# Three stretches of a transformer tower re-ordered: the first feed-forward's products, its quantised integers, and the start of the expert layer

## The chip, the cores and the metric

One Trainium2 chip, one NeuronCore. The metric is the device time of one execution of the whole program in microseconds (us). The program runs five compute queues side by side: TensorE (PE, with its weight loads as PEld), VectorE (DVE), ScalarE (ACT), GpSimd (POOL), and the queue that issues the DMAs (SP).

## What is computed

A tower of four blocks, each an attention and a feed-forward, over 4 x 512 tokens of 256 channels, all in float32. The change touches the feed-forward of the first block and the one of the second. Cut to these (`normed` is a LayerNorm without gain):

```python
# first feed-forward, h = h + _L0_ffn_ref(normed(h), ...)
def act_qdq(x):                         # quantise by the largest value of the WHOLE tensor
    scale = maximum(max(abs(x)) / 32767, 1e-12)
    return clip(round(x / scale), -32768, 32767) * scale
x = act_qdq(x)
up   = act_qdq(x @ lpbq_dequant(w_up).T)          # 256 -> 768
gate = act_qdq(x @ lpbq_dequant(w_gate).T)        # 256 -> 768
sig  = fixed_qdq_u16(sigmoid(gate))
gate = act_qdq(gate * sig)
o    = act_qdq(gate * up)
return o @ lpbq_dequant(w_down).T                 # 768 -> 256

# second attention ends with a LayerNorm with gamma and beta;
# expert layer, h = h + _L1_ffn_ref(normed(h), ...)
logits = _normalize(x) @ _normalize(sim_matrix, 0) - sigmoid(gates)   # 16 experts
gated  = relu(logits)
inactive = no expert of a token is above 0
mask   = gated > 0, or for an inactive token the two largest logits (top_k, lower index first)
rw     = softmax(where(mask > 0, gated, -inf))
q, k, v = sum over e of rw[e] * (x @ proj[e])     # 16 experts x 64, for q, k and v
... causal attention of one head of 64, then a product with o_proj, weighted by rw
```

Every `act_qdq` needs the largest absolute value of its whole tensor before the first integer can be made, so the feed-forward falls into passes.

## The kernel before

The program is a row of stages. A stage is one block of code for each engine; all engines meet at its end, and at its start POOL clears the semaphores of the stage before last. Within a stage the engines are ordered by semaphores alone, and each engine executes its list strictly in order. The tokens are cut into B = 4 batches of T = 512 (TPB = 4 tiles of 128 rows); channels into CT = 2 tiles; the 768 inner channels into FT = 6 tiles.

**First feed-forward** (`quantised_ffn`), three stages:

- `f0u`: DVE normalises and rounds the tokens of a batch (lines 1548, 1515, 1516), PE turns them (L1602), ACT copies them out (L1575), and PE makes the products with the gate and the up weights by turns (L1617), one of 512 columns each, 48 in all, through six PSUM banks. ACT copies a gate product to `G` (L1587), and takes sign and absolute value of an up product to `Us` and `U` (L1589, L1590). DVE takes the largest value of each (L1563). At the very end POOL reduces both maxima over the partitions (L1535).
- `f0q`: two passes over 12 parts of 1024 columns. The first makes the gate's integers `Gi` (DVE L1687, ACT L1733, POOL L1658 for parts 10 and 11), the sigmoid (ACT L1738), its integers (DVE L1701), the absolute values (ACT L1742) and their product with its maximum (DVE L1706). While it runs POOL makes the integers of the up values, parts 0 to 7 (L1661); parts 8 to 10 are made by ACT behind the first pass (L1746) and part 11 by DVE in the second (L1719). Then POOL reduces the maximum (L1670), and the second pass rounds (ACT L1752) and multiplies by the up integers (DVE L1722).
- `f0d`: for each batch of 4 tiles, 3072 columns wide, ACT makes integers (L1812), DVE puts the signs on in three operations (L1779, L1781, L1789), PE multiplies by the down weights (L1823) and DVE adds to `h` (L1802).

**Expert layer** (`mixture`, stage `m_r`). Its weights are loaded by SP during the second attention's twelfth of sixteen steps (`mixture_weights.load`). At the stage's start POOL spreads the rows `gates`, `gamma` and `beta` over the partitions (L2047, L1845); DVE finishes the attention's LayerNorm for batch 0 (L2350 to L2372); POOL adds `beta` and adds the result to `h` (L2054, L2057); only then DVE takes the statistics of `h` (L2350), normalises (L2359), PE turns the rows (L1952), multiplies by the similarity matrix (L2102), and DVE makes the routing weights (`route`). For the two largest logits `route` compares all 16 x 16 pairs of experts: four operations and a sum over 1024 columns (L2400, L2428). ACT sums the squares of the normalised rows for `_normalize` (`lengths`, L2259, L2270). Then PE runs twelve groups of products a batch (`project`, L2113, 8 matmul records each, two groups ahead of DVE), and DVE weights and sums each (L2450, L2457). The routing of batch b + 1 is spread over groups 7 to 10 of batch b.

## Time and profile before

| | us |
|---|---|
| median of three runs | 2184.5 |
| lowest and highest run | 2177.6 and 2192.65 |
| the profiled execution | 2185.97 |
| its span on the core | 2184.2 |

Engine busy time in the span: PE 1831.7 us (84%), DVE 1468.7 (67%), ACT 858.5 (39%), POOL 305.9 (14%); the mean granted clock of PE is 0.926 of its full speed. PE is the busiest engine, but the work is a row of stages, and PE stands in some of them. To read the kernel one takes one stage at a time: who works in it, and what ends the waits.

### The profile page before, as it was taken

The numbers are of one execution on the slowest core, as the hardware profiler recorded it, in microseconds if no ns is written. First come the engines' busy times: TensorE is split into PE (matmuls) and PEld (weight loads), VectorE is DVE, ScalarE is ACT, GpSimd is POOL, SyncE is SP. The second block draws the span as 40 slices with busy tenths as digits, with TensorE's granted clock in tenths as the row PEclk, the third lists the DMA queues.
The fourth block names the chain that finished last, engine by engine and source line by source line (L and its number), as shares of the span: only waits on it lengthen the run. The fifth ranks groups of instructions, "written<-read, shape, count | busy, mean of one in ns | idle before, by whom it ended". The sixth has DMA issues, their size and how long they took to land. (4 is left out here: it accounts for less than half of the span.)

```text
span 2184.2 us, 24516 instructions
## 1 busy us (share of the span) xinstructions
PE 1831.7 (84%) x8480; PEld 1011.8 (46%) x8548; DVE 1468.7 (67%) x2767; ACT 858.5 (39%) x1517; POOL 305.9 (14%) x361
## 2 busy tenths in 40 slices
PE   7779989792288999948899988978868898899797
PEld 6534445341262333324445565646634454444365
DVE  5477777447858777539777457678857666399715
ACT  1245445356516666721221113411136455522332
POOL 3001112005101111210000000000003345200200
PEclk9889999896698999969999999989988999899899
DMA  6143221000013222200000010000014232000000
GB/s 221 39 92 73 52 66 30 1 0 0 10 52 104 73 70 55 93 15 0 1 1 0 1 44 1 0 20 1 1 50 105 78 88 78 1 0 0 1 10 29
DMA packets 88863, 85.04 MB, mean 39 GB/s; under 512 B 13717, under 2 KB 83875, under 8 KB 88484
## 3 DMA queue, kind: packets, MB, share of 16 engines
q1 hardware_dynamic: 88740, 83.46, 13.8%
q8 instruction: 69, 1.13, 0.2%
q14 instruction: 54, 0.44, 0.1%
HBM read 62.44 MB, written 20.97 MB: 38 GB/s over the span
## 5 line engine op out<-in xcount | busy, mean ns | idle before, releaser
L1233 ACT ACTIVATE a_pt<-a_ps 128x512 f32<-128x512 f32 (+1 forms) x608 | 327.1, 579 | 266.9 <-PE a_ps L661 133.2
L966 DVE TENSOR_REDUCE a_nmf<-a_ps 128x2 f32<-128x1024 f32 (+2 forms) x224 | 253.6, 1145 | 82.4 <-PE a_ps L644 41.3
L644 PE MATMUL a_ps<-a_ks_,a_qs 96*128 96x512 bf16 (+3 forms) x768 | 252.6, 341 | 46.1 <-DVE a_nmf L966 12.8
L661 PE MATMUL a_ps<-a_qs,a_ks_ 128*128 128x512 bf16 (+3 forms) x711 | 227.9, 327 | 3.6 <-POOL a_qs L1283 1.9
L2113 PE MATMUL m_r_ps<-m_wq,m_r_xfb 128*128 128x512 f32 x384 | 179.3, 614 | 3.4 <-DVE m_r_prod L2450 3.4
L682 PE MATMUL a_ps<-a_pt,a_vsb 128*32 128x512 f32 (+3 forms) x1536 | 164.3, 500 | 7.5 <-POOL a_pt L1290 4.4
L1283 POOL COPY a_qs<-a_mrow 32x2048 bf16<-32x2048 bf16 x48 | 91.5, 1906 | 533.9 <-ACT a_mrow L1171 533.8
L661 PEld LDWEIGHTS a_ps<-a_qs,a_ks_ 128*128 128x128 bf16 x768 | 74.9, 98 | 179.4 <-ACT a_pt L1233 83.0
L956 DVE CUSTOM_DVE_ANT_0 a_ps<-a_ps,a_maskb 128x128 f32<-128x128 f32 (+3 forms) x256 | 118.8, 520 | 37.0 <-PE a_ps L644 28.5
L644 PEld LDWEIGHTS a_ps<-a_ks_,a_qs 96*128 96x128 bf16 x768 | 74.5, 99 | 120.1 <-DVE a_nmf L966 42.7
L3202 PE MATMUL i_s_ps<-i_s_xfb,i_wx 128*128 128x512 f32 x256 | 116.0, 596 | 0.0
L549 PE MATMUL a_ps<-a_xfb,a_wqk 128*128 128x512 f32 x192 | 102.6, 674 | 15.7 <-DVE a_wks L1047 5.8
L2113 PEld LDWEIGHTS m_r_ps<-m_wq,m_r_xfb 128*128 128x128 f32 x384 | 72.4, 196 | 85.6 <-issue 78.5
L1823 PE MATMUL f0d_ps<-f_down,f_U 128*128 128x256 f32 x192 | 43.1, 388 | 78.0 <-DVE f_U L1789 78.0
L2450 DVE TENSOR_TENSOR m_r_prod<-m_r_ps,m_r_rwb 128x1024 f32<-128x1024 f32 x48 | 58.6, 1221 | 49.5 <-PE m_r_ps L2113 48.9
L664 PE MATMUL a_ps<-a_maskt,identb 128*128 128x512 bf16 (+3 forms) x256 | 76.2, 300 | 6.5 <-POOL a_qs L1283 5.2
L1823 PEld LDWEIGHTS f0d_ps<-f_down,f_U 128*128 128x128 f32 x192 | 37.4, 196 | 84.1 <-DVE f_U L1789 78.8
L852 DVE SCALAR_TENSOR_TENSOR a_rb<-a_ps,a_bqk,a_hib 128x512 f32<-128x512 f32 x48 | 35.8, 750 | 59.6 <-ACT a_hib L1149 47.9
L3202 PEld LDWEIGHTS i_s_ps<-i_s_xfb,i_wx 128*128 128x128 f32 x256 | 49.1, 192 | 51.3 <-issue 46.8
L1290 POOL TENSOR_SCALAR_AFFINE_SELECT a_pt<-a_pt 128x256 f32<-128x256 f32 x128 | 53.1, 421 | 109.1 <-ACT a_pt L1233 108.7
L549 PEld LDWEIGHTS a_ps<-a_xfb,a_wqk 128*128 128x128 f32 x192 | 38.8, 216 | 61.0 <-issue 42.9
L3381 PE MATMUL i_f_ps<-i_w,i_f_hid 128*128 128x256 f32 x256 | 57.7, 387 | 2.7 <-DVE h L3509 2.7
(485 smaller groups left out, 3527.0 us busy)
## 6 DMA issues: line engine op xcount, KB each, us to landing
a_qs<-a_scratch SPq DMA_DIRECT2D x288, 64.0 KB, 2.9
a_ks_<-a_scratch SPq DMA_DIRECT2D x288, 64.0 KB, 3.0
a_scratch<-a_hib SPq DMA_DIRECT2D x48, 128.0 KB, 1.8
a_scratch<-a_midb SPq DMA_DIRECT2D x48, 128.0 KB, 1.8
a_scratch<-a_lob SPq DMA_DIRECT2D x48, 128.0 KB, 1.7
tok_x1b<-in_xT SPq DMA_DIRECT2D x2, 2048.0 KB, 9.5
m_wq<-in_m_wqkv SPq DMA_DIRECT2D x1, 3072.0 KB
tok_x0b<-in_xT SPq DMA_DIRECT2D x4, 512.0 KB, 6.2
```

The costliest lines, as they stand in the source:

```text
L549: mm = nc.tensor.matmul(s.ps[:, bank, :], w.wqk[:, i * 2 * C + m * P:i * 2 * C + (m + 1) * P], xf[:, i * T:(i + 1) * T], start=i == 0, sto ...
L644: mm = nc.tensor.matmul(s.ps[:, bank, o:o + W], qs[x.g][0:R, j * T + t * P:j * T + (t + 1) * P], ks[x.g][0:R, j * T:j * T + W], start=True ...
L661: mm = nc.tensor.matmul(s.ps[:, bank, o:o + W], ks[x.g][:, j * T + kt * P:j * T + (kt + 1) * P], qs[x.g][:, j * T + q0:(j + 1) * T], start ...
L664: mm = nc.tensor.matmul(s.ps[:, bank, o:o + W], c.identb[:, :], maskt[x.bp][:, kt * T + q0:(kt + 1) * T], start=False, stop=kt > 0)
L682: mm = nc.tensor.matmul(s.ps[32 * j:32 * j + 32, 7, q0:T], vs[x.par][:, (kt * GH + j) * 32:(kt * GH + j + 1) * 32], pt[kt % 2][:, j * T + ...
L956: one = nc.vector.tensor_tensor_reduce(scores, scores, m, 1.0, -3e38, ALU.add, ALU.max, nm[x.par][:, first + jj:first + jj + 1])
L966: nc.vector.tensor_reduce(nm[x.par][:, first:first + n_], scores, AX.X, ALU.max).then_inc(s["mx"], 1)
L1233: nc.scalar.activation(to, copy_rows(s.ps[:, bank, 0:heads * (T - q0)], T - q0), ACT.Exp).then_inc(s["ex"], 1)
L1283: nc.gpsimd.tensor_copy(copy_rows(qs[x.g][96:P, :], T), mrow[x.par][96:P, None, :].to_broadcast([32, GH, T])).then_inc(s["rp"], 1)
L1823: mm = nc.tensor.matmul(s.ps[:, t % 4, 0:C], ob[b % 2][:, i * T + j * P:i * T + (j + 1) * P], w.down[:, i * C:(i + 1) * C], start=i == 0, ...
L2113: mm = nc.tensor.matmul(s.ps[:, 4 + 2 * (n % 2) + u, :], xf[b % 2][:, i * T + j * P:i * T + (j + 1) * P], wq[:, i * 3 * EH + q * EH + u * ...
L3202: mm = nc.tensor.matmul(s.ps[:, 2 * b + m, :], wx[:, f * C + m * P:f * C + (m + 1) * P], xf[b][:, f * T:(f + 1) * T], start=m == 0 and f = ...
```

## The change

Three groups of edits.

1. `f0u` and `f0q`. All 24 up products come first, then all 24 gate products. The turned tokens keep a buffer for each batch (`xfb` is twice as large). The up maximum is reduced by POOL in the middle of the stage, DVE makes its scale two gate products later, and ACT makes the up integers, one part behind each gate product from the seventh to the eighteenth. In `f0q` POOL has no elementwise work left, only the two reductions; DVE no longer computes the up scale there; of the gate's integers ACT makes parts 5, 8 and 11 and DVE the other nine.
2. `f0d`. Batch 0 goes tile by tile: ACT, signs and product in four cuts of 128 tokens, and PE starts on each.
3. Expert layer. The rows `gamma` and `beta` are loaded with the expert weights, and POOL spreads them and `gates` at the end of the second attention's stage. For batch 0 DVE adds `beta` and adds to `h` itself. The row length comes from the variance: ACT takes a second root of it, in place of four squared sums and a root. The sigmoid of `gates` is made of an exponential and a reciprocal. The two largest logits are found one after the other, by a maximum, a comparison, and a descending index against ties, all on 64 columns.

The core of the diff:

```diff
@@ attention, end of POOL's list
+            if more is not None and more.spread is not None:
+                pool.wait_ge(s["pre"], 2 * B)
+                pool.wait_ge(s["rp"], CORE_STEPS)
+                pool.wait_ge(s["vs"], CORE_STEPS)
+                pool.wait_ge(more.loaded, more.loads)
+                more.spread()
@@ f0u, POOL
-                    pool.wait_ge(s["m"], 2)
-                    for i, m in enumerate(("maxg", "maxu")):
+                    for i, m in enumerate(("maxu", "maxg")):
+                        pool.wait_ge(s["m"], i + 1)
@@ f0u, DVE
                     for b in range(B):
                         if b + 1 < B:
                             front(b + 1)
-                        for m in range(2 * FT):
...
+                        for m in range(FT):
+                            largest(U, FT * b + m)
+                    largest_of_half(0)
+                    for n in range(HALF, 2 * HALF):
+                        if n == HALF + 2:
+                            dve.wait_ge(s["all"], 1)
+                            scale(ch, "maxu", col["sx"], "su", "ru")
+                            dve.sem_inc(s["su"], 1)
+                        largest(G, n)
+                    largest_of_half(1)
@@ f0u, ACT
+                    for n in range(HALF, 2 * HALF):
+                        act.wait_ge(s["gu"], n + 1)
+                        nc.scalar.copy(G[:, columns(n)], s.ps[:, 2 + n % 6, :]).then_inc(s["ev"], 1)
+                        i = n - HALF - 6
+                        if i == 0:
+                            act.wait_ge(s["su"], 1)
+                            act.wait_ge(s["ev"], HALF)
+                        if 0 <= i < NW:
+                            nc.scalar.activation(up_integers(i), part(U, i), ACT.Identity, scale=col["ru"]
+                                                 ).then_inc(s["ua"], 1)
@@ f0u, PE
+                    for b in range(B):
                         pe.wait_ge(s["xf"], 2 * b + 2)
+                        for m in range(FT):
+                            if m == 3 and b + 1 < B:
                                 turn(b + 1)
+                            product(w.up, FT * b + m)
+                    for n in range(HALF, 2 * HALF):
+                        product(w.gate, n)
@@ f0q
-                gate_by_act, gate_by_pool, up_by_act, up_by_vector = (5, 9), (10, 11), (8, 9, 10), (11,)
+                gate_by_act = (5, 8, 11)
@@ f0d, DVE
+                    for j in range(TPB):
+                        signs(0, j + 1, tile_cut(j))
+                        front(0, j + 1, tile_cut(j))
+                    signs(1, through(1))
@@ mixture_weights
+    def spread():
+        for buf in (m.gates, gamma, beta):
+            nc.gpsimd.partition_broadcast(buf[:, :], buf[0:1, :], P).then_inc(m.rows, 1)
@@ mixture, POOL
-            pool.wait_ge(m.loaded, m.loads)
-            nc.gpsimd.partition_broadcast(gates[:, :], gates[0:1, :], P).then_inc(s["gb"], 1)
-            spread_rows(k, pool, s["ld"], row_items, [gamma[:, :], beta[:, :]], s["gb"])
-            pool.wait_ge(s["gb"], 3)
...
-            residual(0)
@@ mixture, ACT deviation(b)
+                if b:
+                    act.wait_ge(s["rw"], b)
+                nc.scalar.activation(s["nn"][:, :], s["mv"]..., ACT.Sqrt, scale=float(C))
@@ mixture, DVE residual_norm(b)
+                if b == 0:
+                    dve.wait_ge(s["g1"], 1)
+                    ch.link(nc.vector.tensor_tensor(yv, yv, beta[:, None, :].to_broadcast([P, TPB, C]), ALU.add))
+                    nc.vector.tensor_tensor(tokens(h, 0), tokens(h, 0), tokens(y1, 0), ALU.add).then_inc(s["hd"], 1)
@@ mixture, DVE route(b)
+                def largest_one(o):
+                    cr.link(nc.vector.tensor_reduce(s["top"][:, :], l3, AX.X, ALU.max))
+                    tt(k3, l3, each(s["top"]), ALU.is_equal)
+                    tt(k3, k3, s["desc"][:, None, :].to_broadcast([P, TPB, E]), ALU.mult)
+                    cr.link(nc.vector.tensor_reduce(s["top"][:, :], k3, AX.X, ALU.max))
+                    tt(o, k3, each(s["top"]), ALU.is_equal)
-                tt(big, lf, le, ALU.is_equal)
-                tt(big, big, s["lower"]..., ALU.mult)
-                tt(big2, lf, le, ALU.is_gt)
-                tt(big, big, big2, ALU.add)
-                cr.link(nc.vector.tensor_reduce(l3, big, AX.X, ALU.add))
+                largest_one(o3)
+                cr.link(nc.vector.scalar_tensor_tensor(s["lgb"], s["one"], -3e38, s["lgb"], ALU.mult, ALU.add))
+                largest_one(t3)
+                tt(o3, o3, t3, ALU.add)
```

## Rows read from the trace of the kernel before

**Rows 1.** Windows: stretch, its length, busy us of each engine (instructions), PE's clock, DMA.

```profile
419.00:508.00 89.00, 87.53 (x216) 39.71 (x216) 37.65 (x61) 43.05 (x78) 0.00 (x0) 0.97 0.00 0
508.40:553.40 45.00, 0.00 (x0) 0.00 (x0) 41.23 (x55) 33.36 (x31) 34.37 (x12) 0.51 0.00 0
...
941.00:975.00 34.00, 6.29 (x28) 5.78 (x28) 11.21 (x35) 8.99 (x19) 10.89 (x11) 0.52 0.08 23
975.00:1034.00 59.00, 52.58 (x130) 23.69 (x129) 55.14 (x96) 7.72 (x18) 4.72 (x2) 0.93 0.00 0
987.00:990.00 3.00, 3.00 (x4) 1.18 (x4) 2.96 (x10) 0.30 (x1) 0.00 (x0) 0.50 0.00 0
```

**Rows 2.** Timeline, stage f0u: start us, duration us, engine, line, operation [idle before].

```profile
504.85 0.59 ACT L1587 COPY f_G<-f0u_ps 128x512 f32<-128x512 f32 x1 [0.63 <-PE f0u_ps L1617]
```

**Rows 3.** Timeline, stage f0q: DVE, POOL and ACT, in order of time.

```profile
511.47 0.21 DVE L1505 TENSOR_SCALAR f_sc<-f_sc 128x1 f32<-128x1 f32 x1
...
512.46 2.08 DVE L1687 TENSOR_SCALAR f_Gi<-f_G,f_sc 128x1024 int16<-128x1024 f32 x3
...
514.45 0.68 DVE L1701 TENSOR_SCALAR f0q_sqb<-f0q_sigb 128x1024 uint16<-128x1024 f32 x1
...
517.65 6.14 POOL L1661 TENSOR_SCALAR f_U<-f_U,f_sc 128x1024 int16<-128x1024 f32 x2 [8.21 <-issue]
...
537.62 1.27 DVE L1701 TENSOR_SCALAR f0q_sqb<-f0q_sigb 128x1024 uint16<-128x1024 f32 x1
...
539.07 1.88 DVE L1706 CUSTOM_DVE_ANT_0 f_G<-f0q_gab,f0q_sqb 128x1024 f32<-128x1024 int16 x1 [0.17 <-DVE f0q_sqb L1701]
...
548.54 3.21 ACT L1746 ACTIVATE f_U<-f_U,f_sc 128x1024 int16<-128x1024 f32 x3
...
552.06 1.23 DVE L1706 CUSTOM_DVE_ANT_0 f_G<-f0q_gab,f0q_sqb 128x1024 f32<-128x1024 int16 x1 [0.17 <-DVE f0q_sqb L1701]
...
557.27 0.38 POOL L1670 PARTITION_ALL_REDUCE f_sc<-f0q_m  x1 [5.93 <-issue]
```

**Rows 4.** Timeline, start of stage f0d: signs, product, PE's start, DVE's first addition.

```profile
578.25 1.76 DVE L1779 TENSOR_TENSOR f_Gi<-f_Gi,f_Us 128x3072 uint16<-128x3072 uint16 x1
580.04 0.96 DVE L1781 TENSOR_SCALAR f_Gi<-f_Gi 128x3072 uint16<-128x3072 uint16 x1
581.12 3.36 DVE L1789 TENSOR_TENSOR f_U<-f0d_oib,f_Gi 128x3072 f32<-128x3072 int16 x1
...
584.53 43.13 PE L1823 MATMUL f0d_ps<-f_down,f_U 128*128 128x256 f32 x192 [78.00 <-DVE f_U L1789]
...
593.18 1.33 DVE L1802 SCALAR_TENSOR_TENSOR h<-f0d_ps,f_sc,h 128x256 f32<-128x256 f32 x3
```

**Rows 5.** Timeline, end of the second attention and start of the expert layer.

```profile
921.69 2.50 POOL L1297 TENSOR_TENSOR a_x<-a_x,a_rows 128x512 f32<-128x512 f32 x2
...
944.08 1.38 DVE L2359 TENSOR_SCALAR a_x<-a_x,m_r_mv,m_r_rsv 128x256 f32<-128x256 f32 x4
...
950.14 0.29 POOL L2047 PARTITION_BROADCAST m_gates<-m_gates  x1 [25.96 <-issue]
...
951.40 1.23 DVE L2372 TENSOR_TENSOR a_x<-a_x,a_gamma 128x1024 f32<-128x1024 f32 x1 [5.94 <-POOL a_beta L1845]
...
958.33 2.33 POOL L2054 TENSOR_TENSOR a_x<-a_x,a_beta 128x1024 f32<-128x1024 f32 x1 [7.04 <-issue]
...
963.11 1.41 DVE L2350 BATCH_NORM_STATS2 m_r_stt<-h 128x6 f32<-128x256 f32 x4 [9.74 <-POOL h L2057]
...
965.50 3.47 DVE L2359 TENSOR_SCALAR m_r_xsb<-h,m_r_mv,m_r_rsv 128x256 f32<-128x256 f32 x4
```

**Rows 6.** Timeline, routing of batch 0 and PE's wait behind it.

```profile
977.22 1.23 DVE L2400 TENSOR_TENSOR m_r_big<-m_r_lgb 128x1024 f32<-128x1024 f32 x1
...
984.01 0.22 DVE L2400 TENSOR_TENSOR m_r_ebuf<-m_r_ebuf,m_r_pos 128x64 f32<-128x64 f32 x1
...
986.72 8.83 PE L2113 MATMUL m_r_ps<-m_wq,m_r_xfb 128*128 128x512 f32 x16 [2.07 <-DVE m_r_prod L2450]
```

## What I expect before the run

> **What bounds the kernel now.** I read the page first (busy shares), then the windows by stage, then the timelines of the stages that the change touches. The windows are to show which engine fills a stage [rows 1]. In 419 to 508 us, the product stage of the first feed-forward, PE is busy 87.53 of 89 us: it sets the pace there, and nothing that happens on DVE (37.65) or ACT (43.05) counts as long as PE is fed. In 508.4 to 553.4, the gate pass, PE does nothing, DVE is busy 41.23 of 45, POOL 34.37 and ACT 33.36: DVE sets the pace. In the down products, from 584.53, PE runs 43.13 us without a gap [rows 4]. In 941 to 975, the start of the expert layer, no engine is busy half of the time (PE 6.29, DVE 11.21, POOL 10.89 of 34): here the stage is a chain in which each engine waits for another. From 975 PE has 52.58 of 59 and DVE 55.14: the two are close.
>
> So the change works on two serial stretches in which PE stands idle, and a microsecond taken from their chain is a microsecond of the end. PE-bound stretches can give only their gaps.
>
> In the gate pass the timeline shows why it is so long [rows 3]. The same operation of the same shape, DVE's sigmoid integers, takes 0.68 us at 514.45 and 1.27 at 537.62; DVE's product takes 1.88 at 539.07 and 1.23 at 552.06. POOL's parts run from 517.65 on and are through by about 551.3 (557.27 less the gap of 5.93), so the short durations are those without POOL. DVE is slowed by POOL, not by its own work.
>
> **First feed-forward, products.** 48 products stay 48, and 24 transposes stay; PE is busy 87.53 us for 216 records, so at most 87.53 / 48 = 1.82 us a product and the stage keeps its length as long as ACT follows. In the second half ACT has for each product a copy of 0.59 us [rows 2] and, behind twelve of them, a part of up integers of 3.21 / 3 = 1.07 [rows 3]: 1.66 us, under 1.82. Cost nothing; the cover is PE's own time and the six banks. Without the cover it would be 12 x 1.07 = 13 us. The new waits: DVE waits for the up maximum two products into the second half, with the gate maxima queued behind it; nothing but the stage's end waits for these, 22 products or some 40 us later. ACT waits for the up scale before its first part, with the gate copies behind; it comes there four products (7 us) after DVE, and PE has six banks. Free as well. At the end the last eviction is one copy and not a sign and an absolute value, less one ACT operation of a copy's shape, 0.59 us [rows 2]: **-0.6**.
>
> **Gate pass.** DVE drops the up scale, which runs from 511.47 to 512.46, 1.0 us [rows 3]. POOL drops its ten parts, so DVE's operations cost what they cost without POOL: nine parts of gate integers at 2.08 / 3 = 0.69, and twelve times 0.68 + 0.17 (the gap before the product) + 1.23 = 2.08. The first part is made by 511.47; from there eight parts and twelve pairs are 5.5 + 25.0 = 30.5, so DVE ends at 542.0. ACT has 24 + 3 operations at 1.07 = 28.9 us and can start when the first part is made, so it ends at about 540.5, and DVE's last two operations follow. The two are nearly level, and with buffers of two parts they will now and then wait for each other: I take 543. Before, the last product ended at 552.06 + 1.23 = 553.3: **-10.3**. The bounds: -11.3 if nothing waits, and -2 if DVE kept 1.27 and 1.88 on most parts.
>
> **The reduction behind it.** POOL's reduction starts at 557.27, 4 us after the last product, "5.93 <- issue": it waits for nothing in the trace [rows 3]. The same kind of gap stands before POOL's first up part (8.21 us) [rows 3] and before its addition of `beta` (7.04 us) [rows 5]: each time POOL changes between an elementwise operation and one that crosses partitions. In the change POOL does only reductions from the first block's end through this stage, so no such gap is left. With 0.3 us of ordinary latency: **-3.7**, bounds -3.9 and 0 (if the gap is something else). The Trainium skill, GPSIMD Engine Reference, Instruction dispatch, says that the first call to a freshly loaded kernel costs about 6 us with no instruction in the profile; the rows of 5.93, 7.04 and 8.21 lie at or above it, and by its figure the whole gap behind the last up part would go, as by the rows.
>
> **Second pass.** DVE's own up part (0.69) goes: **-0.7**.
>
> **Down products.** The first tile needs a quarter of the signs and of the product, (1.76 + 0.96 + 3.36) / 4 = 1.5 us plus small starts, so PE begins some 2.0 us after 578.25 and not at 584.53 [rows 4]. That is 4 us, but most of it is lost again. PE's fifth tile needs DVE's first addition (four banks), and in DVE's list that addition still stands behind the signs and products of two batches and the signs of a third; before, it came at 593.18. Nine more instructions at some 0.1 us put it at 594.1. Four tiles take PE 4 x 43.13 / 16 = 10.8 plus 1.3 for the slow clock at the start, so PE ends the fourth at about 592.4 and stands until about 594.7, where before it reached the fifth at 596.6. So 1.9 us at best; and a stall of about this length, 2.07 us at 986.72 [rows 6], was followed by a window at clock 0.50 [rows 1], 1.2 GHz in place of 2.4, so some 1.5 us of it may go back. I take **-0.5**, bounds -1.9 and +1.
>
> First feed-forward: 0.6 + 10.3 + 3.7 + 0.7 + 0.5 = **15.8 us**.
>
> **Expert layer, front.** DVE's scaling of batch 0 ends at 944.08 + 1.38 = 945.46; then it idles 5.94 us for POOL's broadcasts, multiplies by `gamma` (1.23), and idles 9.74 us until POOL has added twice; the statistics of `h` start at 963.11 [rows 5]. After: `gamma`, `beta` and `h` on DVE, 3 x 1.23 = 3.7 us, the similarity's three small operations at an estimated 0.25 each (small ones take 0.21 and 0.22 [rows 3, 6]), so the statistics start at about 950.1: **-13.0**.
>
> POOL's broadcasts now stand behind the attention's last addition, which ends at 921.69 + 2.50 = 924.2 [rows 5]. With a gap of 7 to 8.2 us before them and 951.40 - 950.14 = 1.3 us of their own they are done by 934, and the stage ends at 941: hidden, with 7 us to spare. The two loads more on SP are the last that it issues in that stage, and nothing stands behind them.
>
> Against this stands where POOL's set-up goes. Its memsets and selections (of its 10.89 us in that window about 5 remain [rows 1]) ran beside the normalising, which took 3.47 us for four operations that took 1.38 at 944.08 [rows 5]: 2.1 us of disturbance. They now run at the stage's start, beside the scaling and the three big operations. The normalising gets 2.1 back; the scaling may lose as much, and each big operation with two SBUF inputs may go from 1.23 to 1.88 as in the gate pass [rows 3]. Bounds of the sum: -2.1 (all POOL work falls into waits) and +2.0 (scaling 2.1, three operations 0.65 each, less 2.1). I take 0. The Trainium skill, GPSIMD Engine Reference, Specifications, says that POOL shares its SBUF interfaces with VectorE and contends with DVE instructions in a 2-port mode or with two SBUF inputs; that speaks against moving the two additions to DVE next to POOL's set-up, and the rows of the gate pass agree with it. By it the upper bound, +2.0, would be the value, and the sum below 2150.
>
> The second root and the squared sums that go are small operations on ACT beside PE's transposes, and pull in opposite directions: nothing.
>
> **Routing of batch 0.** From 977.22 to 984.01, 6.8 us: four operations of 1.23, a sum and two small ones [rows 6]. After: two times five operations on 64 columns and four more, 14 at 0.22 + 0.03 = 3.5 us. So DVE is 3.3 us earlier against PE, and PE's stall of 2.07 us before its third group [rows 6] goes: **-2.1**. With it goes the slow clock behind it: 16 records took 8.83 us there against 16 x 87.53 / 192 = 7.3 in the product stage, which ran at 0.97 [rows 1]: **-1.5**.
>
> **Later batches.** Routing of batches 1 to 3 is 3.3 us shorter on DVE each, among groups in which DVE is busy 55.14 of 59 us and PE has 6.4 us of gaps (2.07 of them counted) [rows 1]. The length of a group on PE remains. Bounds 0 and 3 x 3.3 = 10 us; I take **-4**.
>
> Expert layer: 13.0 + 0 + 2.1 + 1.5 + 4 = **20.6 us**.
>
> **Sum.** 15.8 + 20.6 = 36.4 us. The profiled execution took 2185.97 (span 2184.2 and 1.8 around it), 1.5 above the median: 2185.97 - 36.4 = 2149.6, and against the median 2148.1. I forecast **2148**.
>
> **Rivals.**
> *Only the expert front pays.* The gate pass stays at its pace because ACT and DVE hand two buffers to and fro, and DVE's long durations come with that. For it: ACT's 28.9 us leave little slack. Against: the same shapes run at 0.68 and 1.23 on both sides of POOL's work. Then the pass gives 1 and not 10.3: gain 27, 2157.
> *PE takes the rest back.* The set-up disturbance is at its upper bound, the later batches give nothing, PE's stall stays, and the down products lose 1: 36.4 - 2.0 - 4 - 3.6 - 1.5, and less 5 of mutual waits in the gate pass, is 20.3: 2164, within 1%. For it: stretches filled by PE swallow what other engines save.
> *The change does not do what it says:* the gaps of POOL come back elsewhere, before the broadcasts. They have 7 us of room at 934; only from a gap of 15 us on would the attention's end wait. That costs nothing at the sizes seen.
> *Slower.* PE's clock. The new stall in the down products, or an earlier start of the groups, leaves PE at 1.2 GHz in a stretch that it fills. Work that lasts double cancels the gain from 36 us on, and makes the kernel slower by over 1% from 58 us on. The twelve tiles behind the stall are 12 x 2.7 = 32 us, 2180, not enough alone; all of the down products and batch 0's share of the groups (43 + 47) would give 2238. Against: of the 16 records behind the stall of 2.07 us only 1.5 us was lost [rows 6].
>
> **Chances.** The likeliest (gain 29 to 46): 0.72. Only the expert front: 0.12. PE takes the rest back: 0.11. Slower by the clock: 0.05. About 1% (21.8 us) is what a measurement of this kernel can tell from no change. Faster by over 1%: 0.72 + 0.12 + a quarter of the third = 0.87. Within 1%: 0.09. Slower: 0.04. Range: the terms all low give a gain near 19, all high near 45, and the runs shown lie 7 us either side; 2136 to 2166 leaves out no more than 2 in 10.
>
> **What would show it.** In the first feed-forward: no POOL operation in the gate pass; DVE's integers near 0.68 and its products near 1.23 throughout; the pass 32 us long; the reduction right behind the last product; PE's first down product about 2 us after the stage's first sign operation, and a gap of 2 us before its fifth tile. In the expert layer: broadcasts before the attention's end, DVE without a wait from scaling to statistics, PE's first transposes some 13 us earlier after the stage's start, no stall at the third group. Wrong would be: DVE still at 1.88 with POOL silent; the product stage longer than 89 us (ACT late); a gap of POOL at the attention's end that holds the stage; PE at 0.50 over more than a few us behind the new stall.

## The result, and the profile after

The changed kernel takes 2136.3 us (median of four runs, 2135.4 to 2139.0), the kernel before 2182.3 in the same measurement. The ratio is 0.9771 (95% interval 0.9746 to 0.9796): 46 to 50 us, or 2.3%, faster. Against the 2184.5 us of the forecast that is 2134.5, where 2148 was forecast and 2136 was the lower end of the range: the direction and most of the mechanisms held, the gain was forecast 10 to 14 us too small. A second measurement of the changed kernel gave 2136.4 and 0.9772. The profiled execution took 2138.99 us, its span 2136.9, 47.3 less than before.

The page of after: busy time of PE, and the clock that PE was granted in 40 slices of the span. The kernel before kept PE busy for 1831.7 us.

```profile
PE 1824.9 (85%) x8480; PEld 1009.9 (47%) x8548; DVE 1450.6 (68%) x2814; ACT 858.8 (40%) x1496; POOL 269.0 (13%) x349
...
PEclk9889999898698999979999999999989999999899
```

PE does the same work and is still the engine with the most of it. Of the 47 us, 40 are time in which it stood; by the other 7 its own busy time is shorter, at a higher mean clock (0.935, 0.926 before). DVE is 18 us less busy (1468.7 before), POOL 37.

The windows of after, which answer to [rows 1]: the product stage, the gate pass, the start of the expert layer and its first groups.

```profile
424.00:513.00 89.00, 86.31 (x215) 38.98 (x213) 39.34 (x68) 55.69 (x91) 0.70 (x2) 0.98 0.00 0
513.70:545.00 31.30, 0.00 (x0) 0.00 (x0) 28.59 (x48) 28.58 (x29) 0.35 (x1) 0.50 0.00 0
...
928.00:951.00 23.00, 7.31 (x29) 6.41 (x30) 16.98 (x44) 4.83 (x9) 6.10 (x6) 0.53 0.12 35
951.00:1009.00 58.00, 53.69 (x144) 24.59 (x143) 54.17 (x120) 8.29 (x14) 5.33 (x3) 0.98 0.00 0
```

The product stage stays 89 us long although ACT has 55.69 us of work there and not 43.05: PE covers it. The gate pass is 31 us and not 45, with POOL silent but for one reduction. The start of the expert layer is 23 us and not 34, and DVE works in three quarters of it, where it worked in a third.

Where the 47 us are, from the starts of the same instructions in the traces before and after (each stretch runs to the start of the next). The last column is from a second trace of the changed kernel, described below:

| stretch | forecast | measured | second trace |
|---|---|---|---|
| ahead of the first feed-forward (no code changed) | 0 | +3.5 | +7.1 |
| products (`f0u`) | -0.6 | -0.7 | -0.7 |
| integers (`f0q`) | -14.7 | -17.4 | -17.4 |
| down products to the start of the expert layer | -0.5 | +1.2 | +0.4 |
| expert layer, to its first turning on PE | -13.0 and 0 | -11.7 | -11.7 |
| routing of batch 0, to DVE's first product | -2.1 - 1.5 | -3.1 | -3.1 |
| groups and later batches | -4 | -10.9 | -12.8 |
| the stages behind (no code changed) | 0 | -8.2 | -9.0 |
| sum | -36.4 | -47.3 | -47.2 |

The stretches that the change touches give 42.6 us in the first trace and 45.3 in the second. The rest is in code that is the same in both kernels.

The timeline of the gate pass of after, which answers to [rows 3]: DVE, and at 544.24 POOL's reduction.

```profile
528.43 0.69 DVE L1698 TENSOR_SCALAR f0q_sqb<-f0q_sigb 128x1024 uint16<-128x1024 f32 x1
529.29 1.23 DVE L1703 CUSTOM_DVE_ANT_0 f_G<-f0q_gab,f0q_sqb 128x1024 f32<-128x1024 int16 x1 [0.17 <-ACT f0q_gab L1735]
530.44 0.08 DVE L1703 DVE_READ_ACCUMULATOR2_ANT f0q_mx<- 128x1 f32 x1
530.44 0.75 DVE L1686 TENSOR_SCALAR f_Gi<-f_G,f_sc 128x1024 int16<-128x1024 f32 x1
...
542.71 1.23 DVE L1703 CUSTOM_DVE_ANT_0 f_G<-f0q_gab,f0q_sqb 128x1024 f32<-128x1024 int16 x1 [0.19 <-ACT f0q_gab L1735]
...
544.24 0.35 POOL L1675 PARTITION_ALL_REDUCE f_sc<-f0q_m  x1 [31.93 <-DVE f0q_m L1706]
```

The long durations of [rows 3], 1.27 and 1.88, are gone everywhere (0.68 to 0.69 and 1.23), and DVE never waits longer than 0.23 us in the pass. From 528.43 to 530.44 a pair takes 2.01 us. The reduction starts 0.3 us after the last product.

The front of the expert layer of after, which answers to [rows 5], in order of time.

```profile
917.01 0.29 POOL L1984 PARTITION_BROADCAST m_gates<-m_gates  x1 [6.14 <-issue]
...
930.75 3.31 DVE L2351 TENSOR_SCALAR a_x<-a_x,m_r_mv,m_r_rsv 128x256 f32<-128x256 f32 x4
930.82 0.95 POOL L2071 MEMSET m_r_selb<- 128x1024 bf16 x1 [12.65 <-issue]
...
932.72 4.56 POOL L2080 TENSOR_SCALAR_AFFINE_SELECT m_r_selb<-m_r_selb 128x1024 bf16<-128x1024 bf16 x3
934.10 2.18 DVE L2362 TENSOR_TENSOR a_x<-a_x,a_gamma 128x1024 f32<-128x1024 f32 x1
936.31 2.04 DVE L2365 TENSOR_TENSOR a_x<-a_x,a_beta 128x1024 f32<-128x1024 f32 x1
938.38 1.23 DVE L2366 TENSOR_TENSOR h<-h,a_x 128x1024 f32<-128x1024 f32 x1
...
940.12 1.40 DVE L2342 BATCH_NORM_STATS2 m_r_stt<-h 128x6 f32<-128x256 f32 x4
...
942.61 1.38 DVE L2351 TENSOR_SCALAR m_r_xsb<-h,m_r_mv,m_r_rsv 128x256 f32<-128x256 f32 x4
```

The broadcasts are done 10 us before the stage begins at 928. DVE runs from the scaling to the statistics without a wait. But POOL's set-up now lies beside the scaling, `gamma` and `beta`: 3.31, 2.18 and 2.04 us, and the fourth operation, which comes when POOL is through, 1.23.

### The profile page after: what moved, and what is told of

Same layout as the page of the kernel before. It is cut to its first block and busy times, and to the rows that moved or that the text cites. A ratio compares the mean times of both kernels' runs of the same rounds, so it can differ in the third digit from the quotient of the medians.

```text
span 2136.9 us, 24507 instructions
## 1 busy us (share of the span) xinstructions
PE 1824.9 (85%) x8480; PEld 1009.9 (47%) x8548; DVE 1450.6 (68%) x2814; ACT 858.8 (40%) x1496; POOL 269.0 (13%) x349
## 5 line engine op out<-in xcount | busy, mean ns | idle before, releaser
L2116 PE MATMUL m_r_ps<-m_wq,m_r_xfb 128*128 128x512 f32 x384 | 174.8, 602 | 1.8 <-DVE m_r_prod L2456 1.8
L549 PE MATMUL a_ps<-a_xfb,a_wqk 128*128 128x512 f32 x192 | 97.4, 645 | 16.0 <-DVE a_wks L1047 5.9
L1825 PE MATMUL f0d_ps<-f_down,f_U 128*128 128x256 f32 x192 | 46.2, 406 | 57.4 <-DVE f_U L1785 55.5
```

The source lines that it names most:

```text
L549: mm = nc.tensor.matmul(s.ps[:, bank, :], w.wqk[:, i * 2 * C + m * P:i * 2 * C + (m + 1) * P], xf[:, i * T:(i + 1) * T], start=i == 0, sto ...
L1825: mm = nc.tensor.matmul(s.ps[:, t % 4, 0:C], ob[b % 2][:, i * T + j * P:i * T + (j + 1) * P], w.down[:, i * C:(i + 1) * C], start=i == 0, ...
L2116: mm = nc.tensor.matmul(s.ps[:, 4 + 2 * (n % 2) + u, :], xf[b % 2][:, i * T + j * P:i * T + (j + 1) * P], wq[:, i * 3 * EH + q * EH + u * ...
```

## The experiments

**The four parts, each alone on the kernel before.** *First, the products and the integers* (all edits to `f0u` and `f0q`, nothing else):

```diff
-                        for m in range(2 * FT):
+                    for n in range(HALF, 2 * HALF):
+                        product(w.gate, n)
...
-                gate_by_act, gate_by_pool, up_by_act, up_by_vector = (5, 9), (10, 11), (8, 9, 10), (11,)
+                gate_by_act = (5, 8, 11)
```

> The kernel before with the first group of edits alone (products in halves, up integers behind the gate products, POOL out of the gate pass). Theory A, each stage pays its own gain: 17 us less, from a gate pass of 30 us, a reduction right behind it and a second pass of 17; the expert layer as before. Rival B, the gain of the whole change beyond these stages (some 8 us less appeared in stages whose code is the same) comes with this part: 25 us less.

Measured: 2169.5 us against 2185.3, ratio 0.9921 (0.9892 to 0.995), 16 to 17 us. The stretch of the integers is 17.4 us shorter in its trace, to a tenth the same as in the whole change.

*Second, the tile cuts of the down products:*

```diff
+                    for j in range(TPB):
+                        signs(0, j + 1, tile_cut(j))
+                        front(0, j + 1, tile_cut(j))
```

> The kernel before with batch 0 of the down products cut in four tiles, nothing else. Theory A: PE starts 2 us after the stage's first sign operation and stands about 2 to 3 us before its fifth tile, because DVE's first addition still stands behind the signs of the third batch; the whole time within 1 us of before. Rival B: the early start is kept, 2 to 4 us less.

Measured: 2182.7 against 2185.3, ratio 0.9991 (0.9962 to 1.0019): no difference that can be told from none. The timeline of PE in this kernel's down products:

```profile
585.59 13.45 PE L1836 MATMUL f0d_ps<-f_down,f_U 128*128 128x256 f32 x48 [75.62 <-DVE f_U L1796]
600.65 31.32 PE L1836 MATMUL f0d_ps<-f_down,f_U 128*128 128x256 f32 x144 [1.61 <-DVE h L1810]
```

PE starts 4.2 us earlier after the stage's start, stands 1.61 us before its fifth tile, and is busy for 44.8 us, where before it was busy for 43.13 [rows 4].

*Third, the front of the expert layer, with the old search over pairs of experts:*

```diff
+                more.spread()
...
+                    ch.link(nc.vector.tensor_tensor(yv, yv, beta[:, None, :].to_broadcast([P, TPB, C]), ALU.add))
+                    nc.vector.tensor_tensor(tokens(h, 0), tokens(h, 0), tokens(y1, 0), ALU.add).then_inc(s["hd"], 1)
```

> The kernel before with the expert layer's shorter start alone (rows spread at the attention's end, additions on DVE, row length from the variance), the routing by 1024 columns kept. Theory A: PE's first transposes come 11 to 12 us earlier after the stage's start, and 11 to 13 us are left at the end, since the stall at the third group and the later waits stay. Rival B: the front brings most of the expert layer's gain, 20 us or more, because all later groups follow from it.

Measured: 2170.4 against 2185.3, ratio 0.9925 (0.9901 to 0.9948), 15 to 16 us. The front is 11.7 us shorter; the groups behind it keep their length within 1 us.

*Fourth, the new search for the two largest logits alone:*

```diff
-                tt(big, lf, le, ALU.is_equal)
...
+                largest_one(o3)
+                cr.link(nc.vector.scalar_tensor_tensor(s["lgb"][:, :], s["one"][:, :], -3e38, s["lgb"][:, :], ALU.mult, ALU.add))
+                largest_one(t3)
```

> The kernel before with the two largest logits found one after the other, nothing else. Theory A: DVE is 3.1 us earlier in each of four batches; PE's stall at the third group and its waits for DVE in groups 7 to 10 and at each batch's end shrink, 10 to 14 us less. Rival B: PE's groups set the pace and only the first stall goes: 2 to 4 us less.

Measured: 2172.5 against 2185.3, ratio 0.9939 (0.9918 to 0.996), 13 us. DVE's first product comes 3.1 us earlier, and the groups behind it are 9.5 us shorter. (The traced execution gained 18.4 us, because its stages behind, whose code is unchanged, are 7.9 us shorter as well.)

The four medians give 15.8 + 2.6 + 14.9 + 12.8 = 46.1 us, the whole change 46.0. Each of the four is known to some 5 or 6 us only, so that the sums agree this closely is luck. That the parts lie in separate serial stretches and add is seen in the traces: 17.4 for 17.4 in the integers, 11.7 for 11.7 in the front, 3.1 for 3.1 in the routing.

**GpSimd's work put back beside the gate pass.** The changed kernel with ten operations that nothing reads:

```diff
+                    pool.wait_ge(s["sc"], 1)
+                    for n in range(10):
+                        if n:
+                            pool.wait_ge(s["junk"], n)
+                        nc.gpsimd.tensor_scalar(s["spare"][:, :], w.down[:, 0:W], col["rx"], None, ALU.mult
+                                                ).then_inc(s["junk"], 1)
```

> The changed kernel, with ten operations of GpSimd put beside the gate pass again: each multiplies a part of the up values by a number into a spare buffer, one behind the other. Nothing reads them, so the output is the same; this is the position and the size of the ten parts that the change took from GpSimd. Theory A (DVE was slowed by GpSimd's elementwise work on the same memory): DVE's gate integers go from 0.69 back to about 1.27 while these run and its products from 1.23 to about 1.88, the pass goes from 30.2 back to about 42 us, and GpSimd's reduction again starts about 4 us late; the kernel is 14 to 17 us slower than the changed one, about 2151 us. Theory B (DVE's long durations came from the two buffers that ACT and DVE hand to each other): the durations stay at 0.69 and 1.23, and only the reduction's gap of 4 us comes back: 2136 to 2141 us.

Measured: 2157.5 us (2149.8 to 2161.6), 21 more than the changed kernel; the stretch of the integers is 17.4 us longer in the trace, back at its length before. The other 3.5 us of that trace lie in the stages behind. Its timeline, POOL and DVE in order of time:

```profile
519.45 1.23 DVE L1709 CUSTOM_DVE_ANT_0 f_G<-f0q_gab,f0q_sqb 128x1024 f32<-128x1024 int16 x1 [0.18 <-DVE f0q_sqb L1704]
520.27 34.98 POOL L1677 TENSOR_SCALAR f0q_spare<-f_down,f_sc 128x1024 int16<-128x1024 f32 x10 [8.38 <-issue]
...
541.53 1.27 DVE L1704 TENSOR_SCALAR f0q_sqb<-f0q_sigb 128x1024 uint16<-128x1024 f32 x1
542.98 1.88 DVE L1709 CUSTOM_DVE_ANT_0 f_G<-f0q_gab,f0q_sqb 128x1024 f32<-128x1024 int16 x1 [0.17 <-DVE f0q_sqb L1704]
...
561.17 0.38 POOL L1681 PARTITION_ALL_REDUCE f_sc<-f0q_m  x1 [5.92 <-issue]
```

DVE's operations work on the same buffers as in the changed kernel, and slow down beside POOL operations whose data they neither read nor write. The product does so from the first one behind POOL's start (1.74 us at 521.52) to the last; the integers in part (still 0.68 at 524.40 and 528.17, 1.27 at 530.75 and 541.53). The gap before the reduction is back too (5.92 us "issue", behind POOL's last elementwise operation). Both halves of the prediction's account of the gate pass are shown; the two buffers that ACT and DVE hand to each other are the same in both kernels and don't make the durations long. The Trainium skill, GPSIMD Engine Reference, Specifications, says that POOL shares its SBUF interfaces with VectorE and that this is felt by DVE instructions with two SBUF inputs or in a 2-port mode. The trace agrees for the product, which has two such inputs, and gives the size: 1.23 to 1.88.

**The expert layer's set-up behind the second normalising.** The changed kernel with

```diff
-            nc.gpsimd.memset(s["selb"][:, :], 0.0).then_inc(s["sel"], 1)
+            pool.wait_ge(s["nd"], 1)
...
+            nc.gpsimd.memset(s["selb"][:, :], 0.0).then_inc(s["sel"], 1)
```

> The changed kernel, with the expert layer's set-up on GpSimd (memsets and the two selections) put behind the first batch's second normalising instead of at the stage's start. Theory A (the set-up slows DVE's scaling, gamma and beta in the front): the scaling goes from 3.31 to 1.38 us, the two big operations from 2.18 and 2.04 to 1.23, and the statistics of h start 3.7 us earlier; if the set-up does not now slow something on the path, the kernel is 2 to 4 us faster than the changed one, about 2133 us. Theory B (the set-up is only moved: it now runs beside the routing and slows the small operations there, or the selection comes too late for them): less than 1 us.

Measured: 2131.0 us (2129.8 to 2133.7), ratio to before 0.9748 (0.9714 to 0.9781). In its timeline the front reads:

```profile
925.02 1.38 DVE L2352 TENSOR_SCALAR a_x<-a_x,m_r_mv,m_r_rsv 128x256 f32<-128x256 f32 x4
926.44 1.22 DVE L2363 TENSOR_TENSOR a_x<-a_x,a_gamma 128x1024 f32<-128x1024 f32 x1
927.70 1.22 DVE L2366 TENSOR_TENSOR a_x<-a_x,a_beta 128x1024 f32<-128x1024 f32 x1
...
934.63 0.31 POOL L2072 MEMSET m_r_lower<- 128x256 f32 x1 [22.62 <-DVE m_r_xsb L2352]
```

Three operations lose 1.93, 0.96 and 0.82 us, 3.7 together, and the first turning on PE comes 12.0 us after DVE's first statistics of the stage and no longer 15.7. The disturbance was real and all of it was on the path.

**The first additions ahead of the third batch's signs.** The changed kernel with

```diff
-                        if b + 2 < B:
+                        if b and b + 2 < B:
...
+                        if b == 0:
+                            signs(2, through(2))
```

> The changed kernel, with the signs of the third batch put behind the first batch's four additions on DVE, in the down products. Theory A (PE stands 1.9 us before its fifth tile because the first addition waits behind the third batch's signs): the gap goes, and with it the slow clock behind it: 2 to 4 us faster than the changed kernel, about 2133 us. Theory B (PE fills this stage and DVE is near its limit, so a later batch's signs come late in turn): the gap moves to the third batch and nothing is gained.

Measured: 2132.5 us (2130.1 to 2139.0), ratio to before 0.9758 (0.972 to 0.9795). The timeline of PE, and for comparison the two rows of the changed kernel, and the second of them in that kernel's second trace:

```profile
568.81 44.19 PE L1827 MATMUL f0d_ps<-f_down,f_U 128*128 128x256 f32 x192 [55.55 <-DVE f_U L1785]
```

```profile
565.82 13.17 PE L1825 MATMUL f0d_ps<-f_down,f_U 128*128 128x256 f32 x48 [55.51 <-DVE f_U L1785]
580.88 33.01 PE L1825 MATMUL f0d_ps<-f_down,f_U 128*128 128x256 f32 x144 [1.89 <-DVE h L1799]
```

```profile
584.40 31.32 PE L1825 MATMUL f0d_ps<-f_down,f_U 128*128 128x256 f32 x144 [1.88 <-DVE h L1799]
```

With the edit the stall of 1.89 us goes, and so does the slow clock behind it: from PE's start to its last product it is 44.2 us and not 48.1. The slow clock is not there in every execution. In the first trace of the changed kernel the clock was 0.50 for 3.3 us behind the stall (581.3 to 584.6) and PE was busy 46.2 us in all; in the second trace, with the same stall, it was 1.00 (584.4 to 587.8) and PE was busy 44.5. So the edit is worth 3.9 us against the first trace and 2.2 against the second. This is where the 4.2 us of the earlier start were lost in the change.

**Both of these together.**

> The changed kernel with two of the edits tried alone before: GpSimd's set-up behind the first batch's second normalising, and the third batch's signs behind the first batch's additions. Theory A (the two lie in different stages, in front of PE work that starts when they are through, and add): 3.7 us from the front and 3.7 us from the down products, about 2129 us. Theory B (a later start of the expert layer's groups or the attention in between swallows one of them): 2132 us or more.

Measured: 2132.3 us (2130.8 to 2135.3) beside 2136.4 (2130.7 to 2142.8) for the changed kernel in the same series. The front is 3.7 us shorter than in the changed kernel's first trace and the down products 3.9, as alone, but the sum is not better than either alone: the stages behind took 620.1 us in this trace (from the stage behind the expert layer to the first inner layer), 613.6 in the one with the late set-up. The versions lie within each other's spread and can't be ranked by their times.

**The old search for batches 1 to 3 only.** The changed kernel with both searches in `route`, the new one for batch 0:

```diff
+                if b == 0:
                     largest_one(o3)
...
+                else:
+                    tt(big, lf, le, ALU.is_equal)
...
```

> The changed kernel, with the old search over all pairs of experts for batches 1 to 3 and the new one for batch 0 alone. Theory A (in the groups beside which a later batch is routed DVE sets the pace, so all of the 3.3 us of each of three batches reaches the end): about 10 us slower than the changed kernel, 2146 us, and in the trace each of the three batches falls back by 3 us between its eighth product and the next batch's first. Theory B (the prediction's: PE swallows more than half of it): about 4 us slower, 2140 us.

Measured: 2141.1 us (2139.8 to 2144.3), between the two expectations, so the total does not decide; the trace does. Counted from DVE's first product, the 13th product of the row of 48 is 3.2 us late, the 25th 6.2, the last 9.1: each later batch loses about 3 us between its predecessor's eighth and last group. From the last product to the stage's end it is 47.5 us in this trace, 49.4 in the changed kernel's first trace and 47.5 in its second, at a granted clock of 1.00, 0.93 and 1.00; so against the second trace all of the 9.1 reach the end. The windows from the ninth group of the second batch to the third batch's first show why, in the kernel before, in this one, and in the changed one:

```profile
1077.50:1098.90 21.40, 16.42 (x39) 6.32 (x38) 20.82 (x28) 0.00 (x0) 0.00 (x0) 1.00 0.00 1
```

```profile
1042.40:1063.80 21.40, 17.93 (x38) 6.88 (x37) 20.82 (x28) 0.00 (x0) 0.00 (x0) 0.92 0.00 1
```

```profile
1044.90:1063.30 18.40, 16.34 (x39) 6.42 (x39) 17.44 (x36) 0.00 (x0) 0.11 (x1) 1.00 0.00 1
```

DVE is busy 20.82 of 21.40 us with the old search, PE 16 to 18: in these groups DVE sets the pace, and what it saves is saved whole.

**A wait that is already met.** The changed kernel with one wait more for each part of the second pass:

```diff
+                        dve.wait_ge(s["ga"], n + 1)
```

> The changed kernel, with one wait more on DVE ahead of each part of the second pass, on a semaphore that has long reached its value: it stands for the wait that the change removed there. Theory A (a wait that is already met costs DVE about 0.12 us a pair, and the second pass is set by DVE): the pair of products goes from 2.45 back to 2.57 us, the second pass from 17.15 to about 17.8 us, the kernel 0.7 us slower. Theory B (a met wait is hidden, and the pass was shorter for another reason): nothing changes, 17.15 us.

Measured: 2137.3 us; the total can't tell 0.7 us, the trace can:

```profile
546.96 1.23 DVE L1716 CUSTOM_DVE_ANT_0 f_G<-f0q_sqb,f_U 128x1024 f32<-128x1024 uint16 x1 [1.38 <-ACT f0q_sqb L1742]
...
549.52 1.23 DVE L1716 CUSTOM_DVE_ANT_0 f_G<-f0q_sqb,f_U 128x1024 f32<-128x1024 uint16 x1 [0.18 <-ACT f0q_sqb L1742]
```

A pair takes 2.56 us, in the changed kernel 2.45, and the stretch is 0.7 us longer. The second pass was set by DVE, and nearly half of its gain of 1.5 us came from a wait that the change dropped with POOL's and ACT's parts.

**Both kernels once more, and the changed one delayed.** 8.2 us of the gain lie in stages whose code is the same.

> The changed kernel once more, for a second trace of the same program. Theory A (what differs between traces in stages whose code is the same is run-to-run): the start of the first feed-forward and the stretch from the second block's end to the first inner layer move by some us against the first trace of the same kernel, while every stretch that the change touches repeats within 0.3 us; about 2136 us. Theory B (these differences belong to the program): the stages repeat too.

> The kernel before once more, for a second trace of the same program. Theory A (the 7.6 us that the changed kernel's trace is shorter in the stages behind the expert layer, whose code is unchanged, are run-to-run): that stretch lies some us nearer to the changed kernel's 613.5 us than the 621.1 of the first trace. Theory B (the stretch follows from what stands before it): it is 621 us again, within 1 us.

Measured: 2136.4 us (2130.7 to 2142.8) and 2186.2 (2173.7 to 2190.3). From the stage behind the expert layer to the first inner layer, the kernel before takes 621.1 us in both its traces, the changed one 613.5 and 612.7. The rows of the first trace of before and of the second of after:

```profile
1282.10:1903.20 621.10, 528.78 (x2790) 323.30 (x2808) 426.37 (x737) 252.84 (x470) 110.88 (x186) 0.93 0.15 41
```

```profile
1244.00:1856.70 612.70, 521.30 (x2791) 320.46 (x2809) 426.23 (x737) 251.99 (x469) 110.86 (x186) 0.95 0.15 42
```

DVE and POOL do the same in both, ACT within 1 us; PE is busy 7.5 us less for the same products, at a higher clock. So the two traces of each kernel agree here, against the expectation of run-to-run differences. They don't settle whether the difference belongs to the program: the executions of before that were traced took 2186.0 and 2186.9 us, near that kernel's median, but its ten runs of this series go from 2173.7 us at a mean clock of 0.933 to 2190.3 at 0.925, and four of them lie 5 to 13 us below the median. Executions of one program differ by more than these 8 us. Nor do all the touched stretches repeat: the integers, the front and the routing do to 0.1 us, but the down products and the groups are 0.8 and 1.9 us shorter in the second trace of the changed kernel. The stretch ahead of the first feed-forward moves too: 3.5 and 7.1 us over before in the two traces of the changed kernel. Then the changed kernel, with repeated statistics as a delay ahead of that stage, and nothing else:

```diff
+                for _ in range(6):
+                    ch.link(nc.vector.bn_stats(s["stt"][:, 0:6], h[:, 0:C]))
                 statistics(first)
```

> The changed kernel, with six small statistics of DVE more at the start of the stage behind the expert layer, whose results are overwritten: a delay of about 2.4 us there and no other difference. Measured is the stretch from that stage's first statistics to the first inner layer's products, less the delay: 613.5 and 612.7 us in two traces of the changed kernel, 621.1 and 621.2 in two of the kernel before. Theory A (the granted clock of the short PE stretches there depends on when they come): less the delay, the three delayed kernels do not agree, and some lie at 616 to 621 us with a lower granted clock in the same stretches. Theory B (the stretch's length belongs to the changed code ahead of it): 613 us plus the delay in all three, within 1 us.

> The same with twelve, a delay of about 4.8 us. Theory A: the stretch less the delay is another than with six, between 612 and 621 us. Theory B: 613 us.

> The same with twenty, a delay of about 8 us. Theory A: another than with six or with twelve, between 612 and 621 us. Theory B: 613 us.

Measured, one execution each: 2139.2, 2146.4 and 2150.7 us, beside one of the kernel before at 2177.1; delays of 3.1, 5.5 and 9.2 us, and the stretch less the delay 618.1, 617.6 and 618.9. So it does not follow from the changed code ahead alone: with a delay of 3.1 us the stretch is 7.7 us longer. Nor do the three differ among themselves as the first theory had it. The place is seen in the timeline of PE in the third attention, the same products in three kernels: before, after, and after with the delay of 3.1.

```profile
1606.86 5.95 PE L549 MATMUL a_ps<-a_xfb,a_wqk 128*128 128x512 f32 x8 [0.77 <-ACT a_xfb L1140]
1615.56 6.72 PE L549 MATMUL a_ps<-a_xfb,a_wqk 128*128 128x512 f32 x8 [2.76 <-DVE a_rb L852]
```

```profile
1566.67 5.87 PE L549 MATMUL a_ps<-a_xfb,a_wqk 128*128 128x512 f32 x8 [0.77 <-ACT a_xfb L1140]
1575.37 3.70 PE L549 MATMUL a_ps<-a_xfb,a_wqk 128*128 128x512 f32 x8 [2.83 <-DVE a_rb L852]
```

```profile
1572.11 6.72 PE L549 MATMUL a_ps<-a_xfb,a_wqk 128*128 128x512 f32 x8 [2.77 <-DVE a_rb L852]
```

Eight products behind a wait of 2.8 us take 3.70 us or 6.72, with the same work ahead of them. The granted clock, before in two windows and after in one:

```profile
1611.50:1614.80 3.30, 1.30 (x3) 0.23 (x2) 3.13 (x8) 0.69 (x1) 0.00 (x0) 1.00 0.11 40
1614.90:1621.60 6.70, 6.04 (x7) 2.52 (x8) 3.31 (x5) 1.81 (x3) 0.00 (x0) 0.50 0.19 67
```

```profile
1571.20:1579.10 7.90, 5.07 (x13) 1.82 (x12) 6.22 (x12) 2.50 (x4) 0.00 (x0) 1.00 0.19 66
```

Before, the clock had risen to 2.4 GHz and fell back to 1.2 during the wait; after, it stayed up. All 17 traces fall into these two kinds, and they sort by the eight products ahead of the wait: these took 5.85 to 5.88 us in the eight traces with 3.70 behind, and 5.91 to 5.95 in the nine with 6.68 to 6.72. In the former the clock rose at most 4.44 us after the first of the eight began, in the latter at least 4.50 us. The stretch behind the expert layer, less the delay, is 612.7 to 615.9 us in the eight and 617.6 to 621.1 in the nine. So the two kinds differ ahead of the wait by a few hundredths of a microsecond in where the clock's rise falls. That this decides is not shown, and why it falls earlier in one trace than in another is open.

## Why the prediction was right, and where it was not

**Products: right.** -0.7 for -0.6; the product stage kept its length with ACT at 55.69 us.

**Gate pass: right cause, size short by 2.** -12.2 for -10.3, beyond the bound of -11.3. Two steps: I added durations, 0.68 + 0.17 + 1.23 = 2.08, where successive records overlap and a pair takes 2.01 from start to start, some 1 us over the pass; and I charged 1 us for mutual waits that did not come.

**Reduction gap: right**, -3.7 for -3.7, and shown by putting POOL's work back. **Second pass: short by 0.8**, most of it a dropped wait that I had not counted (0.65 us when it was put back).

**Down products: the right steps, and a clock that varies.** PE started 2.1 us after the first sign operation and stood 1.89 before its fifth tile, as forecast. The fifth tile came 1.0 us earlier after the stage's start (17.1 us, 18.2 before) where 1.9 was worked out. Behind the stall 1.5 us of slow clock were put down: there were 2.0 in the first trace (PE busy 46.2 us, without the stall 44.2) and 0.3 in the second. So PE's end came 0.7 us later in the one and 1.0 earlier in the other, where I took 0.5 earlier; both are inside the bounds.

**Expert front: -13.0 was right, the set-up was not nothing.** Of the bounds -2.1 and +2.0 I took the middle; the measured sum is 3.7 lost at the set-up's new place less 2.1 regained at the normalising, +1.6. With the set-up out of the way the front is 15.3 us shorter than before, close to 13.0 and 2.1 together. The row of the gate pass that I had at hand (1.23 to 1.88 beside POOL) was the nearest one and should have been taken.

**Routing of batch 0: the number came out, by another path.** -3.1 for -3.6. The forecast put it on PE, as the stall of 2.07 us before its third group and the slow clock behind. The stall did go. But DVE's first and eighth product, in the kernel before and in the changed one, are

```profile
985.45 1.22 DVE L2450 TENSOR_TENSOR m_r_prod<-m_r_ps,m_r_rwb 128x1024 f32<-128x1024 f32 x1
...
1010.88 1.23 DVE L2450 TENSOR_TENSOR m_r_prod<-m_r_ps,m_r_rwb 128x1024 f32<-128x1024 f32 x1 [0.60 <-PE m_r_ps L2113]
```

```profile
957.33 1.22 DVE L2456 TENSOR_TENSOR m_r_prod<-m_r_ps,m_r_rwb 128x1024 f32<-128x1024 f32 x1
...
982.76 1.23 DVE L2456 TENSOR_TENSOR m_r_prod<-m_r_ps,m_r_rwb 128x1024 f32<-128x1024 f32 x1 [0.60 <-PE m_r_ps L2116]
```

25.43 us apart in both, with PE's stall and without it, and DVE waits for PE in front of the eighth only. So DVE set the pace here, and PE's stall cost nothing. What arrived are the 3.1 us by which DVE's own routing got shorter; that the sum of two PE terms comes near it is luck.

**Later batches: the term that was mis-sized most.** -4 forecast, with bounds 0 and 10; the groups are 10.9 and 12.8 us shorter in the two traces. The run with the old search for batches 1 to 3 shows 9.1 of this to be the search; PE's clock moves the same groups by 1.9 us between two traces of one kernel, and the rest is not attributed. The step that failed is the reading of one window of 59 us, in which DVE had 55.14 and PE 52.58, as two engines close to each other, so that "the length of a group on PE remains". A busy PE is not a PE that others wait for. In that window DVE waited for PE twice, 0.60 and 0.68 us, in front of the eighth and ninth products, and not at all in front of the next three, among which the search lies. Where PE does set the pace is behind that window, in the second batch's first groups. These rows of before would have said so ahead of the run:

```profile
1021.06 1.23 DVE L2450 TENSOR_TENSOR m_r_prod<-m_r_ps,m_r_rwb 128x1024 f32<-128x1024 f32 x1
...
1071.69 1.22 DVE L2450 TENSOR_TENSOR m_r_prod<-m_r_ps,m_r_rwb 128x1024 f32<-128x1024 f32 x1 [3.99 <-PE m_r_ps L2113]
```

**The stages behind: not in the sum at all.** I had PE's clock as a risk on the slow side only. It is worth some 8 us in stages that the change does not touch, so a range for this kernel needs that much on both ends. The lower end of mine, 2136, lies only 3.5 us below the terms' best case (a gain near 45). Whether these 8 us belong to the changed kernel or to the executions that were traced is open.

Of the rivals, "only the expert front pays" fell with the gate pass. "PE takes the rest back" came true for about 3 of its 16 us: 1.6 in the set-up, and 1.2 in the down products in the first trace.

## What to carry to other kernels

Size a saving from the groups in which that very work lies, and ask there which engine waits for which: two busy shares of 93% and 89% looked like a tie, while DVE waited for PE 1.3 us in 59. GpSimd's elementwise work is not free beside a busy VectorE even when nothing depends on it: look for the same shape at two durations, and put such work where VectorE waits. When an early start only moves the stall to the next buffer, mend the order behind it as well, or little is gained. And a few us in stages that a change does not touch can be the clock of the execution that was traced: take a second trace of both kernels before giving them a cause.

## What the runs showed of the hardware

In the stretches that the change touches, POOL's gap at a change between elementwise work and work across partitions was 5.7 to 8.7 us (5.71 in the kernel with the late set-up, 5.92 and 8.38 with POOL's work put back, 8.68 in the one with the tile cuts), as "issue"; it cost nothing where POOL had idled that long anyway. A wait on a semaphore that has long been met costs DVE about 0.1 us (2.45 to 2.56 us a pair). And the same PE work behind the same wait of 2.8 us ran at either clock level, 0.46 or 0.84 us a product, in eight and in nine of the 17 traces; what decides is open.
